# Transposed scores one step closer to their maxima, with the copy of the maxima between a unit's two heads

## The chip, the cores and the metric

The kernel runs on one NeuronCore of a Trainium2 chip. The metric is device time in microseconds (us) of one execution, lower is better. The core's engines run their own instruction streams and wait for each other by semaphores: TensorE (PE, its weight loads listed apart as PEld), VectorE (DVE), ScalarE (ACT), GpSimd (POOL) and SyncE (SP).

## What is computed

A decoder layer over x of shape (2, 256, 128) and a context of shape (2, 512, 128), in three parts, each followed by a residual sum and a layer norm:

```
x = layernorm(x + keep_top_half_else_zero(x flipped in time))        # a row router picks 128 of 256 rows
q, k, v = x @ Wq + bq, ctx @ Wk + bk, ctx @ Wv + bv                  # 16 heads of width 8
w = softmax(q @ k.T / sqrt(8));  x = layernorm(x + concat(w @ v) @ Wo + bo)
x = layernorm(x + shared_expert(x) + sum over the best 2 of 8 experts of sigmoid(logit) * expert(x))
expert(x) = (silu(x @ Wg.T) * (x @ Wu.T)) @ Wd.T                     # inner width 256
```

## The kernel before

Every engine's program is written out by hand. TensorE goes through numbered **steps** n. There are 2 batches of 16 heads; four heads make a **set** g (0 to 7), whose q and k are laid on four bands of 32 partitions (`q_band`, `k_band`), one band per head.

*Scores and maxima.* In step n (0 to 31) `scores(n)` (L1020) multiplies two heads of set n // 4, those of bands 2·jp and 2·jp + 1 with jp = n % 2, into one of the two PSUM buffers `ring`: two matmuls with 32 contracted rows each, so that each works in its own quarter of TensorE's rows. VectorE then takes the row maxima of both heads (L871). `scores(n)` waits until the reduction of step n - 2 is done.

*Maxima into the queries.* When the four reductions of a set are done, GpSimd splits the maxima in a high and a low part (L346, L347), TensorE adds them to the queries in PSUM (`max_rows`, L1063 and L1066), and ScalarE copies the result to `q_max` (L497). This is at `max_step(g)` = 4g + 5.

*Units.* The scores are then computed once more, transposed and with the maximum subtracted. A **unit** u (0 to 31) is two heads (bands 2·jp and 2·jp + 1 with jp = u % 2) by half of the 512 context rows: `scores_t(u)` (L1054) has four matmuls, two per head, and one head's two fill one PSUM bank. ScalarE takes the exponential of each bank (`exps`, L506) into `probs`. `unit_of(n)` says which unit stands in step n: 0, 1, 2 in steps 6, 7, 8, none in step 9, and u = n - 7 from step 10 to step 38.

*Probabilities by v.* `p_v` (L1078) works `PV_LAG` = 8 steps behind; it takes four heads at once, side by side in TensorE's columns. ScalarE copies its result from `o_bank` (`copy_o`, L515) once in eight steps.

*The bank ring.* Heads of units, `max_rows`, and single products (`SIDE`: rows of k and q laid on bands, the transposed x1, and others) pass through three PSUM banks `e_bank` in turn, in the order that `e_ring` writes. `take_slot` makes TensorE wait until the item three places back has been read. Items read by ScalarE are counted by `slot_act`, in the order in which ScalarE reads them.

*The chain of batch 0* (`CHAIN`, at the steps of `CHAIN_AT`): `oT` transposes the attention's outputs, VectorE divides (L745, L752), `hT` transposes back, `attn` multiplies with Wo (L1115), VectorE and GpSimd make the layer norm, `x2T` transposes it (L1124), `router` computes the experts' logits (L1134). VectorE's program after the maxima is, in this order: the chain's parts, `add_router_bias(0)` (L789), `silu_of(0)`, `hidden_of(0)`, `route(0)` (L795 to L807), `silu_of(1)` (L813), `hidden_of(1)` (L821), and so on for expert f.

*Experts.* From step `FIRST_EXPERT` = 40 on, each step has gate and up products of expert f + 2 (L1152, twelve matmuls) and the down product of expert f (L1169). `gate` of f waits until `silu_of(f - 2)` is done, `up` until `hidden_of(f - 2)` is. Gate and up of experts 0 and 1 stand in steps 36 to 39 (`EARLY_UP`). `keep_busy` (L923) is matmuls of ones whose result nobody reads; they stand where TensorE would otherwise pause.

Of the kernel before, what the change touches and what calls it, by code (L numbers as in the profile page):

```python
# [8 lines left out]
ACT = mybir.ActivationFunctionType  # L9
# [3 lines left out]
B, T, S, D = 2, 256, 512, 128  # L13
# [6 lines left out]
SCALE = 1.0 / float(np.sqrt(DH))  # L20
# [5 lines left out]
SETS = 4  # L26
# [5 lines left out]

STEPS_ATT = B * H
UNITS = B * H
PV_LAG = 8
E_BANKS = 3
FIRST_EXPERT = UNITS + PV_LAG

EARLY_UP = {36: (("gate", 0),), 37: (("up", 0),), 38: (("gate", 1),), 39: (("up", 1),)}
STEPS = FIRST_EXPERT + B * FFNS  # L40

LATE = 3


def max_step(g):
    return 4 * g + 5


def unit_of(n):

    u = n - 6 if n < 9 else n - 7
    return u if 0 <= u < UNITS and n != 9 else None

SIDE = {0: (("k0", 1),), 1: (("k0", 2),), 2: (("k0", 3), ("q0", 1)), 3: (("k1", 0), ("q0", 2)),
        4: (("k1", 1), ("k1", 2)), 5: (("k1", 3),), 8: (("q0", 3),), 9: (("x1T", 1),), 10: (("q1", 0),), 14: (("q1s", 0),),
        18: (("q1s", 1),)}

FILLED = (6, 7, 8)


CHAIN = ("oT", "hT", "attn", "x2T", "router")
CHAIN_AT = ((31, 32, 33, 35, 37), tuple(FIRST_EXPERT + f for f in (1, 2, 3, 5, 6)))


def e_ring():
# [11 lines left out]
SLOTS = e_ring()  # L80
# [2 lines left out]
BY_ACT = ("half", "max", "k0", "q0", "k1", "x1T", "q1", "q1s")  # L83


def taken_by_act(item):

    return sum(before[0] in BY_ACT for before in SLOTS[:SLOT_OF[item] + 1])


def decoder_layer(nc, x_rows, x_flip, row_router, ctx_t, wq_bq, wk_bk, wv, wo_wr, bv_bo_br, w_gate, w_up, w_down, out):
    ctx = ExitStack()
    with ctx:
# [305 lines left out]
        def _(act):  # L399
# [35 lines left out]
            def filled(item):  # L435
                act.wait_ge(slot_full, SLOT_OF[item] + 1)
                return slot_bank(item)
# [43 lines left out]
            def empty(item):  # L481

                kind, i = item
                src = filled(item)
                if kind in ("k0", "k1"):
                    band_of(int(kind == "k1"), i, src[:, :]).then_inc(slot_act, 1)
                elif kind == "q0":
                    nc.scalar.copy(q_band[:, 0, i, :], src[:, 0:T]).then_inc(slot_act, 1)
                elif kind == "q1s":
                    nc.scalar.copy(q_band[:, 1, 2 * i:2 * i + 2, :].rearrange("p s t -> p (s t)"), src[:, :]).then_inc(slot_act, 1)  # L490
# [5 lines left out]
                    act.wait_ge(slot_full, SLOT_OF[("half", 4 * g - 5, 1)] + 1)  # L496
                nc.scalar.copy(q_max[:, g % 2, :], src[:, 0:T]).then_inc(slot_act, 1)  # L497

            def exps(u):
                w, jp = u // 2, u % 2  # L500
                if w >= 3 and jp == 0:

                    act.wait_ge(pv_done, w - 2)
                for half in range(2):
                    src = filled(("half", u, half))
                    nc.scalar.activation(probs[:, w % 3, 2 * jp + half, :, :], src[:, :].rearrange("p (c t) -> p c t", c=2),  # L506
                                         ACT.Exp, scale=SCALE).then_inc(slot_act, 1)

            def copy_o(pair):

                act.wait_ge(pv_done, 4 * (pair + 1))
                if pair >= 2:

                    act.wait_ge(slot_full, SLOT_OF[("oT", 0)] + 1)
                nc.scalar.copy(o_sb[:, pair % 2, :], o_bank[:, 0:T]).then_inc(o_moved, 1)  # L515
# [49 lines left out]
            v_of(1)  # L565
            copy_q(0)
            for n in range(FIRST_EXPERT):
                if n in (17, 25, 33):
                    copy_o((n - 17) // 8)
                if unit_of(n) is not None:  # L570
                    exps(unit_of(n))
                if n == 0:
                    spread_weights()
                for item in SIDE.get(n, ()):
                    if item[0] == "x1T":
                        copy_x1t(1)
                    elif item[0] == "q1":
                        copy_q(1)
                    else:
                        empty(item)  # L580
                if n == 37:
                    tanh_of(0)
                for g in range(B * SETS):
                    if n == max_step(g):
                        q_max_of(g)
            exp_logits(0)
            copy_o(3)
            tanh_of(1)
            for f in range(B * FFNS):
                n = FIRST_EXPERT + f  # L590

# [327 lines left out]
        def _(pe):  # L919
# [164 lines left out]
            def chain_dst(kind, b):  # L1084
                if b == 0:
                    return take_slot((kind, 0)), slot_full
                if kind == "oT":

                    pe.wait_ge(slot_act, taken_by_act(SLOTS[-1]))
                return e_bank[2], chain_full  # L1090

            def outputs_transposed(b):
# [24 lines left out]

            def x2_transposed(b):
                dst, full = chain_dst("x2T", b)
                if b == 1:  # L1120
                    pe.wait_ge(attn_ready, 2)
                pe.wait_ge(x2_ready, b + 1)
                for t in range(TT):
                    last = nc.tensor.transpose(dst[:, P * t:P * t + P], x2[:, TT * b + t, :], ident[:, :])  # L1124
                last.then_inc(full, 1)
# [30 lines left out]
            def down(f):  # L1156
                e = f % FFNS
                pe.wait_ge(hidden_ready, f + 1)
                if f == 0:
                    pe.wait_ge(ld["wd"], 16)  # L1160
                    pe.wait_ge(slot_act, taken_by_act(SLOTS[-1]))
                elif 2 <= f < B * FFNS - 1:
                    if (f - 2) % FFNS == FFNS - 1:
                        pe.wait_ge(y_free, (f - 2) // FFNS + 1)
                    else:
                        pe.wait_ge(scaled_ready, f - 2 - (f - 2) // FFNS + 1)
                for t in range(TT):
                    for c in range(IC):
                        last = nc.tensor.matmul(rows_of(f, t), hidden[:, f % 2, c, P * t:P * t + P],  # L1169
                                                wd_sb[:, e, c, :], start=(c == 0), stop=(c == IC - 1))  # L1170
                    if f == B * FFNS - 1 and t == 0:
                        last.then_inc(first_rows_full, 1)
                last.then_inc(y_full, 1)

            def side(n, item):
                kind, i = item
                dst = take_slot(item)
                if kind in ("k0", "k1"):
                    if n > 3:
                        keep_busy(dst, 1)  # L1180
                    last = k_select_into(dst[:, :], int(kind == "k1"), i)
                elif kind == "q0":
                    last = q_select_into(dst[:, 0:T], 0, i)
                elif kind == "q1s":
                    for s in (2 * i, 2 * i + 1):
                        last = q_select_into(dst[:, T * (s % 2):T * (s % 2) + T], 1, s)
                elif kind == "x1T":
                    last = x1_transposed_into(dst, 1)
                elif kind == "q1":
                    last = q_proj_into(dst, 1)  # L1190
                last.then_inc(slot_full, 1)
# [84 lines left out]
```

## Time and profile before

| | us |
|---|---|
| median of 2 runs (122.83 to 123.16) | 122.99 |
| the profiled execution, its own time | 122.89 |
| its span in the trace | 121.2 |
| granted TensorE clock, mean | 0.998 of full |

Times in the trace count from the start of the span. The profiled execution's own time is 1.7 above its span. Matmuls are pipelined and their ends are modelled, so what a matmul costs the ones behind it is read from start to start, not from its length.

### The profile page before, as it was taken

The numbers are of one execution on the slowest core, as the hardware profiler recorded it, in microseconds if no ns is written. First come the engines' busy times: TensorE is split into PE (matmuls) and PEld (weight loads), VectorE is DVE, ScalarE is ACT, GpSimd is POOL, SyncE is SP. The second block draws the span as 40 slices with busy tenths as digits, with TensorE's granted clock in tenths as the row PEclk, the third lists the DMA queues.
The fourth block names the chain that finished last, engine by engine and source line by source line (L and its number), as shares of the span: only waits on it lengthen the run. The fifth ranks groups of instructions, "written<-read, shape, count | busy, mean of one in ns | idle before, by whom it ended". The sixth has DMA issues, their size and how long they took to land.

```text
span 121.2 us, 2687 instructions
## 1 busy us (share of the span) xinstructions
PE 112.1 (92%) x980; PEld 85.0 (70%) x980; DVE 92.5 (76%) x198; ACT 72.7 (60%) x159; POOL 50.5 (42%) x104
## 2 busy tenths in 40 slices
PE   5987999899999999999997999999999999999930
PEld 5935756576464645555453667999999999999920
DVE  6598599987888878988916357876896699965681
ACT  0295586776989988988777473545465515545200
POOL 7823031489789939568402000222434304432211
PEclk9999999999999999999999999999999999999999
DMA  1899930000000000000000000000000000100001
GB/s 38 230 425 405 416 137 5 0 0 0 0 3 5 3 0 5 0 0 5 0 0 0 5 0 0 0 0 5 0 0 0 8 3 0 43 0 0 5 0 43
DMA packets 2877, 5.43 MB, mean 45 GB/s; under 512 B 432, under 2 KB 2224, under 8 KB 2480
## 3 DMA queue, kind: packets, MB, share of 16 engines
q1 hardware_dynamic: 1568, 4.26, 9.2%
q10 hardware_dynamic: 1296, 0.99, 2.7%
q8 instruction: 8, 0.13, 0.5%
q14 instruction: 5, 0.04, 0.1%
HBM read 4.99 MB, written 0.26 MB: 43 GB/s over the span
## 4 chain that ended last, share of the span: by engine, by line
PE 78%; DVE 6%; issue 5%; DMA 4%; POOL 2%; ACT 1%; POOLq 1%; DVEq 0%
PE ring L1152 21%; PE o_bank L1078 14%; PE e_bank L1169 11%; PE ring L1020 9%; PE e_bank L1054 7%; DMA x_sb<-x_rows_dram 4%; PE e_bank L940 2%; PE e_bank L1063 2%; PE o_bank L923 1%; PE e_bank L941 1%; PE e_bank L945 1%; PE e_bank L1066 1%; PE e_bank L1115 1%; PE e_bank L977 1%; PE e_bank L923 1%
## 5 line engine op out<-in xcount | busy, mean ns | idle before, releaser
L871 DVE TENSOR_REDUCE neg_max<-ring 128x2 f32<-128x1024 f32 x32 | 38.2, 1222 | 5.4 <-PE ring L1020 5.1
L506 ACT ACTIVATE probs<-e_bank 128x512 f32<-128x512 f32 x64 | 34.3, 596 | 9.2 <-PE e_bank L1054 8.6
L396 POOL TENSOR_TENSOR x<-x,scaled 128x256 f32<-128x256 f32 x14 | 10.4, 745 | 30.0 <-ACT scaled L550 17.8
L1078 PE MATMUL o_bank<-probs,v_aug 128*32 128x256 f32 x256 | 20.2, 391 | 0.0
L1054 PE MATMUL e_bank<-q_max,k_band 32*128 32x256 f32 x128 | 18.7, 325 | 0.3 <-ACT q_max L497 0.3
L1169 PE MATMUL e_bank<-wd_sb,ctx_sb 128*128 128x128 f32 x140 | 18.3, 274 | 0.0
L1169 PEld LDWEIGHTS e_bank<-wd_sb,ctx_sb 128*128 128x128 f32 x140 | 17.0, 191 | 0.0
L1020 PE MATMUL ring<-k_band,q_band 32*128 32x512 f32 x64 | 16.0, 494 | 0.0
L813 DVE SCALAR_TENSOR_TENSOR silu<-tanh_sb,ring 128x512 f32<-128x512 f32 x18 | 12.3, 684 | 4.7 <-ACT tanh_sb L534 4.4
L821 DVE TENSOR_TENSOR ctx_sb<-ring,silu 128x512 f32<-128x512 f32 x18 | 12.5, 692 | 3.6 <-PE e_bank L1169 3.2
L550 ACT ACTIVATE scaled<-e_bank,weight 128x128 f32<-128x128 f32 x24 | 7.5, 364 | 11.8 <-PE e_bank L1169 11.8
L1054 PEld LDWEIGHTS e_bank<-q_max,k_band 32*128 32x128 f32 x128 | 12.5, 183 | 2.0 <-issue 0.9
L1020 PEld LDWEIGHTS ring<-k_band,q_band 32*128 32x128 f32 x64 | 5.9, 181 | 11.0 <-issue 8.7
L534 ACT ACTIVATE tanh_sb<-ring 128x512 f32<-128x512 f32 x18 | 10.8, 600 | 4.7 <-PE ring L1152 4.2
L1152 PE MATMUL ring<-x2t_hi,wg_hi 128*128 128x256 f32 x36 | 11.6, 323 | 0.0
L300 POOL TENSOR_TENSOR rstd<-var_eps,neg_half 128x2 f32<-128x2 f32 x5 | 3.6, 711 | 16.6 <-DVE var_eps L627 11.9
L1152 PE MATMUL ring<-x2t_hi,wu_hi 128*128 128x256 f32 x36 | 10.2, 282 | 0.0
L1152 PE MATMUL ring<-x2t_hi,wu_lo 128*128 128x256 f32 x36 | 10.1, 279 | 0.0
L1152 PE MATMUL ring<-x2t_lo,wu_hi 128*128 128x256 f32 x36 | 10.0, 279 | 0.0
L1152 PE MATMUL ring<-x2t_hi,wg_lo 128*128 128x256 f32 x36 | 10.0, 279 | 0.0
L1152 PE MATMUL ring<-x2t_lo,wg_hi 128*128 128x256 f32 x36 | 10.0, 279 | 0.0
L1078 PEld LDWEIGHTS o_bank<-probs,v_aug 128*32 128x32 f32 x256 | 5.1, 108 | 4.3 <-ACT probs L506 0.7
(174 smaller groups left out, 203.1 us busy)
## 6 DMA issues: line engine op xcount, KB each, us to landing
wg_sb<-w_gate_dram SPq DMA_DIRECT2D x1, 1152.0 KB, 8.7
wu_sb<-w_up_dram SPq DMA_DIRECT2D x1, 1152.0 KB, 11.0
wd_sb<-w_down_dram SPq DMA_DIRECT2D x1, 1152.0 KB, 13.3
ctx_sb<-ctx_t_dram ACTq DMA_DIRECT2D x2, 256.0 KB, 5.7
flip_sb<-x_flip_dram SPq DMA_DIRECT2D x2, 128.0 KB, 5.2
x_sb<-x_rows_dram ACTq DMA_DIRECT2D x1, 128.0 KB, 4.3
x_sb<-x_rows_dram SPq DMA_DIRECT2D x1, 128.0 KB, 5.5
out_dram<-x SPq DMA_DIRECT2D x1, 128.0 KB, 1.8
```

What stands on the lines that cost most here:

```text
L396: nc.gpsimd.tensor_tensor(x2_b, x2_b, scaled[:, m % 2, :], ALU.add).then_inc(added, 1)
L506: nc.scalar.activation(probs[:, w % 3, 2 * jp + half, :, :], src[:, :].rearrange("p (c t) -> p c t", c=2), ACT.Exp, scale=SCALE).then_inc( ...
L534: nc.scalar.activation(tanh_sb[:, f % 2, :], g_bank[f % 2], ACT.Tanh, scale=0.5).then_inc(tanh_done, 1)
L550: last = nc.scalar.activation(scaled[:, m % 2, D * t:D * t + D], y[:, D * t:D * t + D], ACT.Copy, scale=weight[:, b, t, e - 1:e])
L813: nc.vector.scalar_tensor_tensor(out=silu2[:, f % 2, :], in0=tanh_sb[:, f % 2, :], scalar=1.0, in1=g_bank[f % 2], op0=ALU.add, op1=ALU.mul ...
L821: nc.vector.tensor_tensor(hidden[:, f % 2, :, :].rearrange("p c t -> p (c t)"), u_bank[f % 2], silu2[:, f % 2, :], ALU.mult).then_inc(hidd ...
L871: nc.vector.tensor_reduce(neg_max[:, g, t, 2 * jp:2 * jp + 2], ring[n % 2][:, :, :], AX.X, ALU.max, negate=True).then_inc(maxima, 1)
L1020: last = nc.tensor.matmul(dst[:, jj, :], q_band[band, b, s, P * t:P * t + P], k_band[band, b, s, :], start=True, stop=True, tile_position= ...
L1054: last = nc.tensor.matmul(dst[:, T * cc:T * cc + T], k_band[band, b, s, P * c:P * c + P], q_max[band, g % 2, :], start=True, stop=True, ti ...
L1078: last = nc.tensor.matmul(o_bank[32 * j:32 * j + 32, 0:T], v_aug[:, b, 2 * cp + cc, 4 * I_OF[s] + j, :], probs[:, w % 3, j, cc, :], start= ...
L1152: last = nc.tensor.matmul(dst[f % 2][:, T * c:T * c + T], w[:, e, P * c:P * c + P], x[:, b, :], start=(k == 0), stop=(k == 2))
L1169: last = nc.tensor.matmul(rows_of(f, t), hidden[:, f % 2, c, P * t:P * t + P], wd_sb[:, e, c, :], start=(c == 0), stop=(c == IC - 1))
```

## The change

`unit_of` brings the units one step forward: units 0 to 3 stand in steps 5 to 8, none in step 9, and u = n - 6 from step 10 to step 37. `max_step(0)` becomes 4 and the others stay at 4g + 5, so the first unit that reads a set's maxima stands in the step after them and no longer two steps after. `PV_LAG` becomes 7, `FIRST_EXPERT` 39; `p_v` stays one step behind a unit's second head. `x2T` moves from step 35 to 36, `router` from 37 to 38, and gate and up of experts 0 and 1 to steps 37 and 38. ScalarE reads a set's maxima between the two heads of the unit of that step, and the count that others wait for is written by a new function `act_order`. Three `keep_busy` matmuls are added ahead of `x2T` of batch 0, and one ahead of a k product of the first steps goes.

```diff
-PV_LAG = 8
+PV_LAG = 7
-EARLY_UP = {36: (("gate", 0),), 37: (("up", 0),), 38: (("gate", 1),), 39: (("up", 1),)}
+EARLY_UP = {37: (("gate", 0),), 38: (("up", 0), ("gate", 1), ("up", 1))}
 def max_step(g):
-    return 4 * g + 5
+    return 4 if g == 0 else 4 * g + 5
 def unit_of(n):
-    u = n - 6 if n < 9 else n - 7
+    u = n - 5 if n < 9 else n - 6
-SIDE = {0: (("k0", 1),), 1: (("k0", 2),), 2: (("k0", 3), ("q0", 1)), 3: (("k1", 0), ("q0", 2)),
-        4: (("k1", 1), ("k1", 2)), 5: (("k1", 3),), 8: (("q0", 3),), 9: (("x1T", 1),), 10: (("q1", 0),), 14: (("q1s", 0),),
-        18: (("q1s", 1),)}
+SIDE = {0: (("k0", 1),), 1: (("k0", 2),), 2: (("k0", 3), ("q0", 1)), 3: (("k1", 0), ("q0", 2)), 4: (("k1", 1),), 5: (("k1", 2),),
+        7: (("q0", 3),), 9: (("k1", 3),), 10: (("x1T", 1),), 11: (("q1", 0),), 14: (("q1s", 0),), 18: (("q1s", 1),)}
-FILLED = (6, 7, 8)
+FILLED = (5, 6, 7)
-CHAIN_AT = ((31, 32, 33, 35, 37), tuple(FIRST_EXPERT + f for f in (1, 2, 3, 5, 6)))
+CHAIN_AT = ((31, 32, 33, 36, 38), tuple(FIRST_EXPERT + f for f in (1, 2, 3, 5, 6)))
+def act_order():
+    items = []
+    for n in range(FIRST_EXPERT):
+        unit, maxima = unit_of(n), [("max", g) for g in range(B * SETS) if max_step(g) == n]
+        side = [item for item in SIDE.get(n, ()) if item[0] in BY_ACT]
+        if unit is None:
+            items += side + maxima
+        else:
+            items += [("half", unit, 0)] + maxima + [("half", unit, 1)] + side
+    return items
...
-                if n in (17, 25, 33):
+                if n in (16, 24, 32):
...
-                if unit_of(n) is not None:
-                    exps(unit_of(n))
+                unit, sets = unit_of(n), [g for g in range(B * SETS) if max_step(g) == n]
+                if unit is not None:
+                    exps(unit, 0)
+                    for g in sets:
+                        q_max_of(g)
+                    exps(unit, 1)
...
-            tanh_of(1)                       # stood behind exp_logits(0) and copy_o(3)
+            tanh_of(1)                       # now ahead of them
...
             def x2_transposed(b):
+                if b == 0:
+                    keep_busy(dst, 3)
...
-                    if n > 3:
+                    if 3 < n < 6:
                         keep_busy(dst, 1)
```

ScalarE around the maxima of sets 2 and 3, steps 12 to 18, before (`probs` is the exponential of one head's bank, so a unit is two of them; L490 lays two rows of q on bands):

```order
L497 CAST q_max<-e_bank 128x256
L506 ACTIVATE probs<-e_bank 128x512 x2
L490 CAST q_band<-e_bank 128x512
L506 ACTIVATE probs<-e_bank 128x512 x4
L515 COPY o_sb<-o_bank 128x256
L506 ACTIVATE probs<-e_bank 128x512 x2
L497 CAST q_max<-e_bank 128x256
```

and after:

```order
L512 CAST q_max<-e_bank 128x256
L520 ACTIVATE probs<-e_bank 128x512 x3
L505 CAST q_band<-e_bank 128x512
L520 ACTIVATE probs<-e_bank 128x512 x2
L529 COPY o_sb<-o_bank 128x256
L520 ACTIVATE probs<-e_bank 128x512 x3
L512 CAST q_max<-e_bank 128x256
```

The copy of the maxima now has one head of its step's unit behind it, and the copy of `o_bank` stands one step earlier.

TensorE in the last steps of the attention, from `x2T` of batch 0 to the first expert step, before (L1152 with `wg` is gate, with `wu` is up; of each product's rows the first stands):

```order
L1124 MATMUL e_bank<-ident,x 128x128 x2
L1054 MATMUL e_bank<-q_max,k_band 128x256 x4
L1078 MATMUL o_bank<-probs,v_aug 32x256 x4
L1152 MATMUL ring<-x2t_hi,wg_hi 128x256
...
L1054 MATMUL e_bank<-q_max,k_band 128x256 x4
L1078 MATMUL o_bank<-probs,v_aug 32x256 x4
L1134 MATMUL e_bank<-wor_sb,x2t 128x8 x2
L1152 MATMUL ring<-x2t_hi,wu_hi 128x256
...
L1054 MATMUL e_bank<-q_max,k_band 128x256 x4
```

and after:

```order
L941 MATMUL e_bank<-all_one 128x128 x3
L1144 MATMUL e_bank<-ident,x 128x128 x2
L1072 MATMUL e_bank<-q_max,k_band 128x256 x4
L1096 MATMUL o_bank<-probs,v_aug 32x256 x4
L1172 MATMUL ring<-x2t_hi,wg_hi 128x256
...
L1096 MATMUL o_bank<-probs,v_aug 32x256 x4
L1154 MATMUL e_bank<-wor_sb,x2t 128x8 x2
L1096 MATMUL o_bank<-probs,v_aug 32x256 x4
L1172 MATMUL ring<-x2t_hi,wg_hi 128x256
```

One unit stands behind `x2T` where there were three, and the router (L1154) stands behind gate and up of both early experts (all left out between) instead of behind the first gate. VectorE's and GpSimd's programs are the same instructions in the same order.

## Rows read from the trace of the kernel before

**Rows 1.** The page: the chain that ended last, by engine.

```profile
PE 78%; DVE 6%; issue 5%; DMA 4%; POOL 2%; ACT 1%; POOLq 1%; DVEq 0%
```

**Rows 2.** Windows of 4 us: length, busy of each engine, clock, DMA share, GB/s.

```profile
52.00:56.00 4.00, 4.00 (x51) 2.15 (x47) 3.80 (x4) 3.44 (x8) 2.63 (x7) 1.00 0.00 0
116.00:120.00 4.00, 0.02 (x1) 0.00 (x0) 2.21 (x9) 0.00 (x0) 0.70 (x1) 1.00 0.05 14
```

**Rows 3.** Timeline (start, length, what) of step 7: scores and unit 1.

```profile
25.20 0.50 PE L1020 MATMUL ring<-k_band,q_band 32*128 32x512 f32 x2
25.30 0.42 PEld L1054 LDWEIGHTS e_bank<-q_max,k_band 32*128 32x128 f32 x4
25.54 0.40 PE L1054 MATMUL e_bank<-q_max,k_band 32*128 32x256 f32 x4
25.86 0.71 PE L923 MATMUL o_bank<-all_one 128*128 128x128 f32 x4
```

**Rows 4.** Timeline, TensorE, steps 25 to 29 of the steady part.

```profile
50.12 0.49 PE L1020 MATMUL ring<-k_band,q_band 32*128 32x512 f32 x2
...
50.59 0.39 PE L1063 MATMUL e_bank<-q_band,ident_r 128*128 128x256 f32 x1
...
51.08 0.64 PE L1078 MATMUL o_bank<-probs,v_aug 128*32 128x256 f32 x8
...
51.65 0.49 PE L1020 MATMUL ring<-k_band,q_band 32*128 32x512 f32 x2
...
52.89 0.49 PE L1020 MATMUL ring<-k_band,q_band 32*128 32x512 f32 x2
...
52.90 0.50 PE L1054 MATMUL e_bank<-q_max,k_band 32*128 32x256 f32 x4
...
53.93 0.50 PE L1020 MATMUL ring<-k_band,q_band 32*128 32x512 f32 x2
...
55.18 0.50 PE L1020 MATMUL ring<-k_band,q_band 32*128 32x512 f32 x2
```

**Rows 5.** Timeline, ScalarE, step 25: both heads, then the maxima.

```profile
50.76 1.08 ACT L506 ACTIVATE probs<-e_bank 128x512 f32<-128x512 f32 x2
...
51.73 0.38 ACT L497 CAST q_max<-e_bank 128x256 fp32r<-128x256 f32 x1
```

**Rows 6.** Timeline, TensorE: the starts of steps 10, 13 and 17.

```profile
29.70 0.50 PE L1020 MATMUL ring<-k_band,q_band 32*128 32x512 f32 x2
...
33.58 0.49 PE L1020 MATMUL ring<-k_band,q_band 32*128 32x512 f32 x2
...
39.31 0.50 PE L1020 MATMUL ring<-k_band,q_band 32*128 32x512 f32 x2
```

**Rows 7.** Timeline from `oT` of batch 0 to the first expert steps.

```profile
59.00 0.66 PE L1098 MATMUL e_bank<-ident,o_sb 128*128 128x128 f32 x4
...
66.68 0.41 PE L1124 MATMUL e_bank<-ident,x 128*128 128x128 f32 x2 [0.82 <-DVE x L633]
...
69.93 0.61 PE L1134 MATMUL e_bank<-wor_sb,x2t 128*128 128x8 f32 x4
...
70.58 0.24 DVE L789 TENSOR_TENSOR logits<-e_bank,bias_sb 128x8 f32<-128x8 f32 x2 [2.24 <-PE e_bank L1134]
...
73.04 0.17 DVE L795 TENSOR_SCALAR e_one<-e_neg 128x16 f32<-128x16 f32 x1 [0.50 <-ACT e_neg L528]
...
74.85 0.39 PE L1152 MATMUL ring<-x2t_hi,wg_hi 128*128 128x256 f32 x1
...
75.25 0.18 DVE L807 TENSOR_TENSOR weight<-prob,top 128x16 f32<-128x16 f32 x1
...
75.89 0.69 DVE L813 SCALAR_TENSOR_TENSOR silu<-tanh_sb,ring 128x512 f32<-128x512 f32 x1 [0.47 <-ACT tanh_sb L534]
...
76.26 0.98 PEld L1169 LDWEIGHTS e_bank<-wd_sb,ctx_sb 128*128 128x128 f32 x8
...
77.15 0.19 PEld L1152 LDWEIGHTS ring<-x2t_hi,wg_hi 128*128 128x128 f32 x1
```

More of the change, by code:

```diff
@@ L83 @@
 BY_ACT = ("half", "max", "k0", "q0", "k1", "x1T", "q1", "q1s")
+def act_order():
[8 more added lines that the diff above has]
+    return items
+ACT_ORDER = act_order()
 def taken_by_act(item):
-    return sum(before[0] in BY_ACT for before in SLOTS[:SLOT_OF[item] + 1])
+    return ACT_ORDER.index(item) + 1
 def decoder_layer(nc, x_rows, x_flip, row_router, ctx_t, wq_bq, wk_bk, wv, wo_wr, bv_bo_br, w_gate, w_up, w_down, out):
@@ L497, in q_max_of, with exps @@
                 nc.scalar.copy(q_max[:, g % 2, :], src[:, 0:T]).then_inc(slot_act, 1)
-            def exps(u):
+            def exps(u, half):
                 w, jp = u // 2, u % 2
-                if w >= 3 and jp == 0:
+                if w >= 3 and jp == 0 and half == 0:
                     act.wait_ge(pv_done, w - 2)
[L504 to L507, printed above, removed]
+                src = filled(("half", u, half))
+                nc.scalar.activation(probs[:, w % 3, 2 * jp + half, :, :], src[:, :].rearrange("p (c t) -> p c t", c=2),
+                                     ACT.Exp, scale=SCALE).then_inc(slot_act, 1)
             def copy_o(pair):
@@ L567, in _ @@
             for n in range(FIRST_EXPERT):
-                if n in (17, 25, 33):
-                    copy_o((n - 17) // 8)
-                if unit_of(n) is not None:
-                    exps(unit_of(n))
+                if n in (16, 24, 32):
+                    copy_o((n - 16) // 8)
+                unit, sets = unit_of(n), [g for g in range(B * SETS) if max_step(g) == n]
[4 more added lines that the diff above has]
+                    exps(unit, 1)
                 if n == 0:
@@ L580, in _ @@
                         empty(item)
+                if unit is None:
+                    for g in sets:
+                        q_max_of(g)
                 if n == 37:
                     tanh_of(0)
-                for g in range(B * SETS):
-                    if n == max_step(g):
-                        q_max_of(g)
+            tanh_of(1)
             exp_logits(0)
             copy_o(3)
-            tanh_of(1)
             for f in range(B * FFNS):
@@ L1087, in chain_dst @@
                 if kind == "oT":
-                    pe.wait_ge(slot_act, taken_by_act(SLOTS[-1]))
+                    pe.wait_ge(slot_act, len(ACT_ORDER))
                 return e_bank[2], chain_full
@@ L1160, in down @@
                     pe.wait_ge(ld["wd"], 16)
-                    pe.wait_ge(slot_act, taken_by_act(SLOTS[-1]))
+                    pe.wait_ge(slot_act, len(ACT_ORDER))
                 elif 2 <= f < B * FFNS - 1:
```

## The prediction

> **What bounds the kernel now.** I read the chain that ended last first, then windows of 4 us, then the timeline of TensorE step by step. 78% of the chain is TensorE's own work [rows 1]. In the steady part of the attention VectorE is at 3.80 of 4.00 and ScalarE at 3.44 [rows 2], so these two follow closely, but they are not what a step waits for: the reductions take 3.80 of 4.00, and TensorE's step is what makes them come late. What the reader is to see is how long a step is and what is in it. Steps 25 to 28 take 1.53, 1.24, 1.04 and 1.25, together 5.06 [rows 4]. Step 25 in pieces: scores and unit 0.47, maxima 0.49, `p_v` 0.57. Step 27 is the clean one, 1.04: here the unit's matmuls start 0.01 behind the scores (52.90 behind 52.89), both pairs run side by side, and the two together cost 0.47. Steps 26 and 28 have 0.2 more: the unit's second head waits for a bank that ScalarE has not read. So the attention is TensorE's own matmuls plus small waits for banks; behind it the experts are TensorE back to back.
>
> **Part 1: which rows of the array a unit shares with the scores.** `scores(n)` uses the bands of jp = n % 2, a unit those of jp = u % 2. Before, u = n - 7 from step 10 on: one is even where the other is odd, so the four bands are four different quarters of the array. Only in steps 6 to 8 was u = n - 6, with both on the same two bands. The trace has such a step, step 7 [rows 3]: the scores start at 25.20, the unit's first matmul at 25.54, the next work at 25.86. That is 0.66 for the two, against 0.44 to 0.47 side by side: **0.22 more**. After the change u = n - 6 holds from step 10 to step 31, so 22 steps become like step 7, and steps 5 to 8 become side by side. The words of the change don't tell this; the two formulas do.
>
> A set of four steps then has 4 x (0.66 + 0.57) + 0.49 = 5.41 of TensorE's work, against 5.06 measured, in which about 0.5 was waiting for banks. The waits of steps 26 and 28 are covered by the 0.34 that a unit now starts behind its scores, so the set grows by 0.35 and not by 4 x 0.22 = 0.88. In sets with rows of q the set before is 5.73 [rows 6], 0.67 more than the other, and it becomes 5.41 + 0.67 = 6.08. Four sets (steps 13 to 28): +1.4. Steps 29 to 31: before from 55.18 to 59.00 = 3.82 [rows 4, 7], after 3 x 1.23 + 0.49 = 4.18: +0.36. Steps 10 to 12: before 33.58 - 29.70 = 3.88 [rows 6]; after three steps of 1.23, the q product that stands there today (3.88 less three steps of 1.04 and about 0.1 of waits, 0.63) and the transposes of x1 (an estimate, 0.2) make 4.52: +0.64. Together **+2.4**. VectorE's reductions, 1.22 each, still fit in such steps.
>
> The row shows one thing more: the unit's weight loads start at 25.30, while the scores of the same bands are in the array [rows 3]. The Trainium skill, "TensorE: Matmul & The Clock Gate", Part 3, The mechanism, says that weight loads overlap with matmuls in flight only where the row group differs. By that the load would come behind the scores and each of the 22 steps would cost 0.11 more than step 7 does. The trace has the load ahead, so the row decides and this is only a rival below.
>
> **Part 2: the copy of the maxima between the heads.** Before, ScalarE takes both heads in 1.08 and then the copy, which starts 1.61 behind the step's start [rows 4, 5]. After, the first head starts about 0.12 later than before, at 0.76; the maxima are full at about 1.27 (0.66 for scores and unit, then the same 0.6 from L1063 on that stands between 50.59 and the copy's readiness); copy to 1.65, second head from there to about 2.24. The copy is early enough: the next step starts at 0.66 + 0.49 + 0.57 = 1.72, and its unit can't start before 1.72 + 0.34 anyway, so TensorE does not wait for `q_max`. But behind the copy stands the second head, and its bank is the one that the next step's second head needs: free at 2.29, wanted at 1.95 to 2.05. The load and two matmuls then end at 2.29 + 0.43 = 2.72 instead of 2.38: **0.34** in each of the steps 14, 18, 22, 26, 30: 1.7. No row shows this wait by itself. Its lower bound is 0 (the second head of step 26 already waits about 0.24 today, and is hidden if ScalarE's starts move up), its upper bound one copy with its handing over, 0.38 + 0.21 = 0.59, so 0 to 3.0 in all; I take 0.34, as the sum of the rows gives it. The copy of `o_bank` now stands in steps 16 and 24, where `p_v` follows 0.66 behind the start instead of 0.96: 0.1 each, 0.2. Together **+1.9**.
>
> **Part 3: steps 4 to 9.** A unit more stands in them. Unit 3 runs beside scores, so it costs nearly nothing; `p_v` adds 0.57. Units 0 to 2 get side by side: -0.66; the transposes of x1 leave (-0.2), one `keep_busy` leaves (-0.24). Against that the first unit waits for the maxima longer, since the copy comes out of a shorter step, and ScalarE has k1 still between the heads: +0.5 to 0.7 of waits. The sum is between -0.3 and +0.3; I take **+0.1** at the start of step 10. This is where the unit more is won for free.
>
> So `oT` starts at 59.0 + 0.1 + 2.4 + 1.9 = 63.4 instead of 59.0, with one unit more behind it.
>
> **Part 4: from `oT` to the experts**, times from its start, before against after. The layer norm's chain is unchanged: before, `x2T` starts at 7.68 after 0.82 of waiting [rows 7]. After, one unit and `p_v` (1.01) more stand ahead, and three `keep_busy` (six passes; four are modelled at 0.71 [rows 3], which is about 0.16 a pass, 0.96): 7.68 - 0.82 + 1.01 + 0.96 = 8.8. The wait of 0.82 is gone, but the filler, which stands ahead of the wait, is paid in full, since x2 was ready at about 7.5. A gate or up is 0.71 (74.85 to 76.26 for both), a down 0.89 (to 77.15) [rows 7]. Then come the transposes 0.34, the last unit with `p_v` 1.0, a gate of 0.9 (its first matmul fills the array anew) and three further products of 0.72, `p_v` 0.5, router 0.45, `p_v` 0.55: gate of expert 2 could start at 14.75, against 15.85 before (74.85) [rows 7]: 1.1 won. It can't. VectorE's order is logits, silu 0, hidden 0, route, silu 1; the router now comes at 13.75 instead of 10.9, logits are done 0.9 behind it (70.82 behind 69.93 [rows 7]), 14.7; silu 0 takes 0.69, and **gate 2 waits until 15.45**. Hidden 0 is done at 16.15, the routing takes 2.4 (73.04 to 75.43 [rows 7]), so until 18.5, silu 1 until 19.25. Gate 3, for which TensorE would be ready at 15.45 + 1.42 + 0.89 = 17.76, **starts at 19.25**; before it was 77.15, that is 18.15 [rows 7]. Together **+1.1** from `oT` to gate 3: a step less, paid back by 0.7 and 1.5 of waiting for VectorE. Before, the routing ran while two units and three products were still to come, and silu 1 at 75.89 was early. From gate 3 on TensorE is back to back with the same work, and nothing is won or lost; ScalarE's table and copies stay beside it.
>
> TensorE pauses of 1.5 don't move the clock: the window from 116 has it idle at 1.00 [rows 2].
>
> **Sum.** 0.1 + 2.4 + 1.9 + 1.1 = +5.5, from the profiled execution's 122.89: **128.4**. The median of the runs is 122.99, 0.1 beside it, and the forecast is not shifted for that.
>
> **Rivals.** (a) *The copy between the heads costs nothing*: Part 2 is only the 0.2, or nothing. 126.5. For it: steps 26 and 28 have waits for banks now, and they may be the same time. Chance 0.22. (b) *Sharing rows costs nothing here*, the end on the other side: the unit's matmuls start within 0.02 of the scores though they use the same bands, the copy then has 0.2 more room as well, and only Parts 3 and 4 are left: 122.89 + 0.1 + 1.1 = 124.1, not slower by what a measurement of this kernel can tell from no change (about 2%). It decides at the first steps from 10 on: below 0.1 of distance it is this. Against it speaks step 7. Chance 0.12. (c) *The tail wins instead of losing*: units one step earlier clear the banks' waits (0.5 a set, of which VectorE's 4 x 1.22 leaves 0.17), with the 0.82 ahead of `x2T` gone and the router's waits hidden. 122.89 - 0.9 - 0.8 - 0.8 = 120.4. Chance 0.04. (d) *The weight loads don't run ahead*: 22 x 0.11 = 2.4 more, 130.8. Chance 0.05; step 7 has them ahead. This is the case of the rule named in Part 1.
>
> **Chances and range.** The forecast has 0.57. Its own bounds are Part 2 from 0.2 to 3.2 and Part 4 from 0 to 1.5: 126 to 129.9. Slower by over 2% (above 125.4) are the forecast, (a) and (d): 0.84. Within 2%: (b), 0.12. Faster by over 2%: (c), 0.04. Without (b), (c) and (d) 0.21 would be left out, so the range takes (b) in and ends at the forecast's upper bound: 124.1 to 129.9.
>
> **What would show it.** Part 1: in each step from 10 to 31 the unit's matmuls start 0.34 behind the scores, and a plain step is 1.23. Part 2: in steps 14, 18, 22, 26, 30 the second head starts 0.3 behind the first, and a set is 5.7 long. Part 3: step 10 at 29.8. Part 4: `x2T` without a wait, gate 2 and gate 3 with 0.7 and 1.5 ahead of them released by VectorE's silu. I am wrong if a plain step stays at 1.04 to 1.25 in mean, or if silu 0 is done before the router.

## The result, and the profile after

The changed kernel takes 128.22 us (median of 11 runs, 127.99 to 128.73), the kernel before 122.83 to 123.16 in four of the ten runs beside it. The ratio is 1.042, interval 1.040 to 1.044: **slower by 4.2%**. In its other six runs the kernel before took 127.24 to 128.21; in later comparisons such runs of it had a mean granted clock of 0.937 to 0.947 instead of 0.986 to 1.000, so the ratio and all ratios below leave them out (the second question below is about them). The profiled execution is 128.23, its span 126.5 instead of 121.2: +5.3.

The chain of the changed kernel, from its page, beside [rows 1]:

```profile
PE 76%; DVE 8%; issue 5%; ACT 3%; DMA 3%; POOL 1%; POOLq 1%; DVEq 0%
```

TensorE still makes most of it, but ScalarE has grown from 1% to 3% and VectorE from 6% to 8%. The two steps about one set's maxima, against [rows 4, 5] (timeline of step 25, which holds them, and of step 26; start, length, what):

```profile
53.51 0.50 PE L1038 MATMUL ring<-k_band,q_band 32*128 32x512 f32 x2
53.62 0.42 PEld L1072 LDWEIGHTS e_bank<-q_max,k_band 32*128 32x128 f32 x4
53.85 0.40 PE L1072 MATMUL e_bank<-q_max,k_band 32*128 32x256 f32 x4
...
54.18 0.39 PE L1081 MATMUL e_bank<-q_band,ident_r 128*128 128x256 f32 x1
54.28 0.60 ACT L520 ACTIVATE probs<-e_bank 128x512 f32<-128x512 f32 x1 [0.46 <-PE e_bank L1072]
...
54.66 0.64 PE L1096 MATMUL o_bank<-probs,v_aug 128*32 128x256 f32 x8
54.77 0.37 ACT L512 CAST q_max<-e_bank 128x256 fp32r<-128x256 f32 x1
55.04 0.60 ACT L520 ACTIVATE probs<-e_bank 128x512 f32<-128x512 f32 x1
...
55.23 0.50 PE L1038 MATMUL ring<-k_band,q_band 32*128 32x512 f32 x2
...
55.57 0.62 PE L1072 MATMUL e_bank<-q_max,k_band 32*128 32x256 f32 x4
...
56.12 0.64 PE L1096 MATMUL o_bank<-probs,v_aug 128*32 128x256 f32 x8
...
56.69 0.50 PE L1038 MATMUL ring<-k_band,q_band 32*128 32x512 f32 x2
...
57.03 0.39 PE L1072 MATMUL e_bank<-q_max,k_band 32*128 32x256 f32 x4
...
57.36 0.64 PE L1096 MATMUL o_bank<-probs,v_aug 128*32 128x256 f32 x8
...
57.93 0.50 PE L1038 MATMUL ring<-k_band,q_band 32*128 32x512 f32 x2
```

Each unit starts 0.34 behind its scores (53.85, 55.57, 57.03), where step 27 of before had 0.01. Step 27, with no maxima about it, is 57.93 - 56.69 = 1.24 instead of 1.04. Step 26 is 1.46: its unit starts on time, but its four matmuls end late, because the second head's bank is read from 55.04 to 55.64; `p_v` follows 0.89 behind the step's start instead of 0.67.

The new wait for `o_bank`, timeline of step 24:

```profile
51.91 0.50 PE L1038 MATMUL ring<-k_band,q_band 32*128 32x512 f32 x2
...
52.42 0.38 ACT L529 COPY o_sb<-o_bank 128x256 f32<-128x256 f32 x1
...
52.94 0.64 PE L1096 MATMUL o_bank<-probs,v_aug 128*32 128x256 f32 x8 [0.30 <-ACT o_sb L529]
```

Behind the attention, timeline from `oT` to gate 3, against [rows 7]:

```profile
63.65 0.66 PE L1116 MATMUL e_bank<-ident,o_sb 128*128 128x128 f32 x4
...
71.58 0.94 PE L941 MATMUL e_bank<-all_one 128*128 128x128 f32 x6
...
72.35 0.38 PE L1144 MATMUL e_bank<-ident,x 128*128 128x128 f32 x2
...
77.26 0.61 PE L1154 MATMUL e_bank<-wor_sb,x2t 128*128 128x8 f32 x4
...
77.91 0.24 DVE L807 TENSOR_TENSOR logits<-e_bank,bias_sb 128x8 f32<-128x8 f32 x2 [3.92 <-PE e_bank L1154]
78.07 0.68 DVE L831 SCALAR_TENSOR_TENSOR silu<-tanh_sb,ring 128x512 f32<-128x512 f32 x1
...
78.89 0.36 PE L1172 MATMUL ring<-x2t_hi,wg_hi 128*128 128x256 f32 x1 [0.45 <-DVE silu L831]
...
81.58 0.18 DVE L825 TENSOR_TENSOR weight<-prob,top 128x16 f32<-128x16 f32 x1
81.68 0.68 DVE L831 SCALAR_TENSOR_TENSOR silu<-tanh_sb,ring 128x512 f32<-128x512 f32 x1
...
82.51 0.35 PE L1172 MATMUL ring<-x2t_hi,wg_hi 128*128 128x256 f32 x1 [1.05 <-DVE silu L831]
```

`x2T` no longer waits; the filler (L941) stands directly ahead of it. VectorE idles 3.92 for the router's result at 77.91, and the first silu, the routing and the second silu then follow each other; gate 2 and gate 3 wait for the two silus.

Where the 5.3 lies, by the starts of the same places (in us):

| | step 10 | `oT` | `x2T` | gate 3 | end | step 10 to `oT` | `oT` to gate 3 |
|---|---|---|---|---|---|---|---|
| before | 29.70 | 59.00 | 66.65 | 77.15 | 121.2 | 29.30 | 18.15 |
| after | 29.61 | 63.64 | 72.24 | 82.48 | 126.5 | 34.03 | 18.84 |

The starts are those of TensorE's first row at each place, a weight load where one comes first. So +4.73 is in steps 10 to 31 and +0.69 from `oT` to gate 3; steps 0 to 9 and everything from gate 3 on are the same within 0.1.

### The profile page after: what moved, and what is told of

Same layout as the page of the kernel before. It is cut to its first block, busy times and chain, and to the rows that moved or that the text cites. A ratio compares the mean times of both kernels' runs of the same rounds, so it can differ in the third digit from the quotient of the medians.

```text
span 126.5 us, 2695 instructions
## 1 busy us (share of the span) xinstructions
PE 116.4 (92%) x984; PEld 89.0 (70%) x984; DVE 92.9 (73%) x198; ACT 73.6 (58%) x159; POOL 50.5 (40%) x104
## 4 chain that ended last, share of the span: by engine, by line
PE 76%; DVE 8%; issue 5%; ACT 3%; DMA 3%; POOL 1%; POOLq 1%; DVEq 0%
PE ring L1172 18%; PE o_bank L1096 13%; PE e_bank L1189 10%; PE ring L1038 10%; PE e_bank L1072 8%; DMA x_sb<-x_rows_dram 3%; PE e_bank L958 2%; PE e_bank L1081 2%; ACT probs L520 2%; PE e_bank L941 1%; PE e_bank L959 1%; PE o_bank L941 1%; PE e_bank L963 1%; DVE silu L831 1%; PE e_bank L1084 1%
## 5 line engine op out<-in xcount | busy, mean ns | idle before, releaser
L889 DVE TENSOR_REDUCE neg_max<-ring 128x2 f32<-128x1024 f32 x32 | 38.8, 1223 | 9.2 <-PE ring L1038 9.1
L520 ACT ACTIVATE probs<-e_bank 128x512 f32<-128x512 f32 x64 | 35.3, 596 | 10.4 <-PE e_bank L1072 10.1
L1072 PE MATMUL e_bank<-q_max,k_band 32*128 32x256 f32 x128 | 15.8, 296 | 0.3 <-ACT q_max L512 0.3
L1072 PEld LDWEIGHTS e_bank<-q_max,k_band 32*128 32x128 f32 x128 | 13.5, 183 | 2.8 <-ACT q_max L512 0.6
L941 PE MATMUL e_bank<-all_one 128*128 128x128 f32 x42 | 7.7, 350 | 1.3 <-DVE all_one L656 1.3
```

What stands on the lines that cost most here:

```text
L889: nc.vector.tensor_reduce(neg_max[:, g, t, 2 * jp:2 * jp + 2], ring[n % 2][:, :, :], AX.X, ALU.max, negate=True).then_inc(maxima, 1)
L941: nc.tensor.matmul(dst[:, 0:P], all_one[:, 0:P], all_one[:, 0:P], start=True, stop=True)
L1072: last = nc.tensor.matmul(dst[:, T * cc:T * cc + T], k_band[band, b, s, P * c:P * c + P], q_max[band, g % 2, :], start=True, stop=True, ti ...
```

## The experiments

The first question is where the 5.3 comes from. The theory: rows of the array shared by scores and unit (some 2.3), the copies on ScalarE (some 2.4), and the router behind the early products (0.7). Rivals: the order of ScalarE's copy is what costs, or the filler ahead of `x2T`. The second question is why the kernel before has runs 4.5 above its usual ones.

**e1_swap.** From step 10 on, scores take the pair of bands that the unit of the step doesn't use. The line stands twice, in VectorE's program and in TensorE's.

```diff
-                g, t, jp = n // 4, n // 2 % 2, n % 2
+                g, t, jp = n // 4, n // 2 % 2, (n + (n >= 10)) % 2
```

> The changed kernel, but from step 10 on the scores take the other two heads of their set in each step (bands of jp = (n + 1) % 2, the maxima's places with them), so that a unit again has other quarters of the array than the scores of its step. Theory (units share the scores' rows): the unit's matmuls start within 0.02 of the scores, a plain step is 1.04 to 1.25 instead of 1.23, and about 2.4 of the 5.3 come back: 125.8, up to 126.5 if the waits for banks in steps 14, 18, 22, 26, 30 grow where the shared rows now cover them. Rival (the closer maxima and the tail cost it all, the shared rows are hidden by VectorE and ScalarE): 128.2 as it is.

Measured 126.26 (125.96 to 126.32), ratio 1.028, interval 1.026 to 1.030. The timeline of its steps 26 and 27:

```profile
53.56 0.50 PE L1038 MATMUL ring<-k_band,q_band 32*128 32x512 f32 x2
...
53.57 0.99 PE L1072 MATMUL e_bank<-q_max,k_band 32*128 32x256 f32 x4
...
54.06 0.29 PEld L1072 LDWEIGHTS e_bank<-q_max,k_band 32*128 32x128 f32 x2 [0.20 <-ACT probs L520]
...
55.06 0.50 PE L1038 MATMUL ring<-k_band,q_band 32*128 32x512 f32 x2
...
55.07 0.50 PE L1072 MATMUL e_bank<-q_max,k_band 32*128 32x256 f32 x4
```

Units start 0.01 behind the scores again and the plain steps are 1.01. But step 26 stays at 1.50: its unit starts 0.33 sooner, and its second head then waits until 54.06. Step 10 to `oT` is 32.08, 1.95 less than after. Sharing is a cost of its own, but where TensorE waits for ScalarE anyway, it hides part of the wait.

**e6_before_shared.** The same line in the kernel before, where it makes units and scores share their bands: that part of the change alone.

> The kernel before with the shared rows alone: from step 10 on the scores take the other two heads of their set, so that a unit has the same quarters of the array as the scores of its step; nothing else is changed. Theory (the shared rows cost what Part 1 of the prediction says): plain steps 1.23, the unit's matmuls 0.34 behind the scores, a set 0.35 longer, and 1.9 to 2.5 more at the transposes of the outputs, which is the end: 124.9 to 125.5. Rival (it costs only together with the closer maxima): 122.9.

Measured 125.15 (124.95 to 125.45), ratio 1.019, interval 1.017 to 1.020. Plain steps are 1.23 to 1.25 and step 10 to `oT` is 31.61: **+2.31 of the +4.73 is the sharing**; taking it away from the changed kernel (e1) gave back 1.95 of these, as the steps behind the maxima then wait longer. Its step 26 is 1.23, without a wait for a bank.

**e3_copylast.** In the changed kernel the copy of the maxima stands behind both heads, as before.

```diff
-            items += [("half", unit, 0)] + maxima + [("half", unit, 1)] + side
+            items += [("half", unit, 0), ("half", unit, 1)] + side + maxima
...
                     exps(unit, 0)
-                    for g in sets:
-                        q_max_of(g)
                     exps(unit, 1)
...
+                for g in sets:
+                    q_max_of(g)
```

> The changed kernel, but ScalarE copies a set's maxima behind both heads of the unit, as before the change. Theory (the second head's bank comes free late in steps 14, 18, 22, 26, 30, 0.23 each): that wait goes, but q_max is ready about 0.5 later, at 2.2 behind the step's start where the next unit could start at 2.06, so 0.14 comes in its place: 127.7. Rival (the place between the heads is what keeps q_max off the path): each of five steps waits 0.4 to 0.5 for q_max, 129.3.

Measured 127.97 (127.6 to 128.05), ratio 1.042, interval 1.040 to 1.044: nothing that can be measured, and step 10 to `oT` is 33.83, only 0.2 less. The timeline of its step 26 (the scores are L1035 here, the unit L1069, `p_v` L1093):

```profile
54.68 0.50 PE L1035 MATMUL ring<-k_band,q_band 32*128 32x512 f32 x2
...
54.70 0.38 ACT L512 CAST q_max<-e_bank 128x256 fp32r<-128x256 f32 x1
...
55.13 0.51 PE L1069 MATMUL e_bank<-q_max,k_band 32*128 32x256 f32 x4
...
55.57 0.64 PE L1093 MATMUL o_bank<-probs,v_aug 128*32 128x256 f32 x8
```

`p_v` is again 0.89 behind the start. The wait has changed its name and not its length: now the unit waits for `q_max` (0.45 behind its scores), and with the copy between the heads it waited for the second head. The work between the maxima and the next unit is one copy and one exponential in either order. So the order is not what costs, which leaves the one step of distance; e8 and e12 below bear on that.

**e5_nofill.** The changed kernel without `keep_busy(dst, 3)` ahead of `x2T`.

> The changed kernel without the three keep_busy matmuls ahead of the transposes of x2. Theory (they are paid in full, since x2 is ready by then): 0.66 less, from 71.58 to 72.24 in the trace of the changed kernel, so 127.5. Rival (TensorE waits for x2 there instead, or its clock falls): 128.2 or more.

Measured 127.7 (127.6 to 127.78), ratio 1.039, interval 1.037 to 1.041: 0.5 less than after. Ahead of `x2T` the filler costs 0.66 (7.94 behind `oT` instead of 8.60), and 0.5 of it reach gate 3.

**e2_router.** The router stands behind the first up product and no longer behind all four.

```diff
+                        if part == ("up", 0):
+                            router(0)
...
-                        if n == at:
+                        if n == at and kind is not router:
```

> The changed kernel, but the router of batch 0 stands behind the up product of expert 0 (step 38), ahead of gate and up of expert 1, and not behind them. Theory (VectorE's order makes silu 0 and the routing wait for the router): logits come 1.9 earlier, gate 2 and gate 3 start without a wait for silu, and the 0.45 and 1.05 of waiting go: 126.7. Rival (TensorE's waits there are made by something else, such as ScalarE's tanh, or come back at a later gate): 127.6 to 128.2.

Measured 126.01 (125.76 to 127.14), ratio 1.028, interval 1.022 to 1.033, and 2.1 less of span, from `oT` to gate 3 16.80 against 18.84. VectorE's rows, timeline:

```profile
75.72 0.24 DVE L807 TENSOR_TENSOR logits<-e_bank,bias_sb 128x8 f32<-128x8 f32 x2 [1.75 <-PE e_bank L1154]
...
79.57 0.68 DVE L831 SCALAR_TENSOR_TENSOR silu<-tanh_sb,ring 128x512 f32<-128x512 f32 x1
```

Both waits for silu are gone, 0.45 and 1.05. The expectation counted those 1.5 and was too small: from `oT` to gate 2 it is 0.73 less than after and from gate 2 to gate 3 1.31 less (2.31 against 3.62). At both places the distance shrank by about 0.3 more than the row of the wait says, so what a stop costs is read from start to start, and the idle time in brackets tells less; what makes the other 0.3 is not shown.

**e7_swap_router.** Both edits, e1 and e2.

> The changed kernel with both the other heads for the scores from step 10 on and the router behind the up product of expert 0. Theory (the two costs are apart, one in steps 10 to 31, one behind them): 128.2 less 2.3 less 2.1, 123.9. Rival (one hides the other): 125 or more.

Measured 124.16 (123.98 to 124.33), ratio 1.010, interval 1.008 to 1.011: the two add up.

**e8_mended.** Both, without the filler, and with the copy last.

> The same as the one before, without the three keep_busy, and with the copy of the maxima behind both heads again: the step less of the change alone. Theory: 123.9 less 0.66, and the second head's waits of 0.5 to 0.6 in five steps, which stand where the shared rows had covered them, become a wait for q_max of 0.3: 122.2 to 122.6, so 0.3 to 0.8 below the kernel before. Rival (a step less brings nothing, TensorE's work is the same): 123.2.

Measured 123.61 (123.5 to 124.05), ratio 1.006, interval 1.005 to 1.008: missed by 1 to 1.4, and also above the 123.2 of the rival. Except for the copy of `o_bank`, all that was known to be lost was taken away, and the kernel is still slower than before. Timeline of its step 26:

```profile
53.50 0.50 PE L1035 MATMUL ring<-k_band,q_band 32*128 32x512 f32 x2
53.56 0.38 ACT L512 CAST q_max<-e_bank 128x256 fp32r<-128x256 f32 x1
...
53.99 0.30 PEld L1069 LDWEIGHTS e_bank<-q_max,k_band 32*128 32x128 f32 x4 [0.31 <-ACT q_max L512]
...
54.99 0.50 PE L1035 MATMUL ring<-k_band,q_band 32*128 32x512 f32 x2
```

The step is 1.49 and `oT` is 31.97 behind step 10, still 2.7 more than before, where the unit behind the maxima had a step more. Of these, 0.7 are in steps 10 to 12, into which the transposes of x1 moved from step 9, and 2.0 in steps 13 to 31. The tail, 16.34 from `oT` to gate 3, gives back 1.8. Its step 26, with the copy behind both heads, is as long as that of e1 (1.50), with the copy between them: here too the order changes nothing.

**e12_lag8.** The changed kernel with `PV_LAG` back at 8 and 40 steps before the experts: `copy_o` stands a step later, and gate and up of expert 1 come in step 39, behind the router.

```diff
-PV_LAG = 7
+PV_LAG = 8
-EARLY_UP = {37: (("gate", 0),), 38: (("up", 0), ("gate", 1), ("up", 1))}
+EARLY_UP = {37: (("gate", 0),), 38: (("up", 0),), 39: (("gate", 1), ("up", 1))}
-                if n in (16, 24, 32):
-                    copy_o((n - 16) // 8)
+                if n in (17, 25, 33):
+                    copy_o((n - 17) // 8)
```

> The changed kernel with PV_LAG = 8 and 40 steps again: units stay one step closer to the maxima, p_v does not, so that the copy of o_bank stands in steps 17 and 25 as before; gate and up of expert 1 go to step 39, which puts the router ahead of up of expert 0. Theory (with p_v closer, it waits for the copy of o_bank in steps 16 and 24, 0.37 each): the transposes of the outputs start 0.7 earlier than in the changed kernel, and with the 2.1 of the router the whole is 125.3. Rival (the 0.37 comes from ScalarE being late, and goes into the next unit): 126.0 as with the router alone.

Measured 125.33 (125.13 to 125.45), ratio 1.021, interval 1.019 to 1.022. Steps 16 and 24 are 1.24 and 1.23 instead of 1.60: the wait for `o_sb` is gone from the list of waits, 0.7 in these two steps; steps 17 and 25 are 0.06 longer each, so that step 10 to `oT` is 33.45, 0.6 less. Step 26 is 1.47, as in the changed kernel (1.46): with `p_v` at its old distance the unit alone, one step closer to the maxima, still makes that step 0.2 longer than in e6. `oT` to gate 3 is 17.38. The kernel is 2.9 below the changed one, but 2.2 of that is what the earlier router alone gave (e2, 126.01). Against e2, which has the same order of router and experts, the step of `PV_LAG` is worth 0.7: the step that `PV_LAG` 7 saves is won only on paper.

**e9_before_tail.** The kernel before with only the changed kernel's later `x2T` and router, and with its early products in steps 37 to 39.

```diff
-EARLY_UP = {36: (("gate", 0),), 37: (("up", 0),), 38: (("gate", 1),), 39: (("up", 1),)}
+EARLY_UP = {37: (("gate", 0),), 38: (("up", 0),), 39: (("gate", 1), ("up", 1))}
-CHAIN_AT = ((31, 32, 33, 35, 37), ...
+CHAIN_AT = ((31, 32, 33, 36, 38), ...
```

> The kernel before with its units and p_v where they were, but the transposes of x2 in step 36 and the router in step 38 ahead of up of expert 0, gate of expert 0 in step 37, gate and up of expert 1 in step 39. Theory (of the change only the later transposes of x2 win, since a unit then stands where TensorE waited 0.82 for the layer norm, and the router is early enough for VectorE): 122.9 less 0.8, 122.1. Rival (silu 0 and the routing wait for the router again, as in the changed kernel, or p_v waits in the last step): 122.9 or more.

Measured **122.05** (121.84 to 122.18), ratio 0.994, interval 0.992 to 0.996: less than both kernels, though by 0.6% only. Its timeline, against [rows 7]:

```profile
66.72 0.44 PE L1124 MATMUL e_bank<-ident,x 128*128 128x128 f32 x2
...
70.29 0.61 PE L1134 MATMUL e_bank<-wor_sb,x2t 128*128 128x8 f32 x4
...
74.05 0.39 PE L1152 MATMUL ring<-x2t_hi,wg_hi 128*128 128x256 f32 x1
```

`x2T` starts where it did, but a unit with its `p_v` stands in front of it instead of 0.82 of idling. Gate 2 is 0.8 sooner.

**e4_before_again.** The kernel before, word for word.

> The kernel before, unchanged, to see its times again: 123.0 in four and 127.2 to 128.2 in six of its ten runs so far. Theory 1 (TensorE's clock is granted lower for a stretch in those of 127.6, as TensorE waits 0.8 ahead of the transposes of x2): the mean clock of such a run is about 0.96 or lower. Theory 2 (something else, such as the loads at the start): the clock stays at 0.99 and the span alone is longer.

Measured 122.9 as the median of 10 runs, ratio 1.000, interval 0.999 to 1.001; two of the ten were at 127.24 and 128.69, with a mean granted clock of 0.946 and 0.938, the other eight at 0.988 to 0.999. So the clock is lower in such runs, as the first theory said; these numbers don't show where it falls.

**e10_before_fill.** The kernel before with `keep_busy(dst, 3)` ahead of its waiting `x2T`.

> The kernel before with the three keep_busy ahead of the transposes of x2, and nothing else. Theory (they stand in the wait of 0.82 and are shorter, 0.66): 122.9, no change, and the runs of 127 to 129 stay as frequent as they are, so they have nothing to do with this wait. Rival (the wait is what sends a run there): none of its runs is above 124.

Measured 122.74 as the median of 12 runs, ratio 0.999, interval 0.998 to 1.001. None of the 12 was above 123.01; of 17 runs of the kernel before beside it two were at 127.4. So the time is as the theory had it, and no run is above 124, as the rival had it. But by two in 17 none in 12 is no rare thing, so this alone shows nothing.

**e11_wait_for_x2.** The changed kernel with `x2T` back in step 35 and without its filler, so that TensorE waits for the layer norm as before.

```diff
-CHAIN_AT = ((31, 32, 33, 36, 38), ...
+CHAIN_AT = ((31, 32, 33, 35, 38), ...
-                if b == 0:
-                    keep_busy(dst, 3)
```

> The changed kernel without the keep_busy and with the transposes of x2 in step 35 again, so that TensorE waits there for the layer norm as in the kernel before, 0.4 to 0.6. Theory (a wait moved, no work moved: what is waited there is not lost twice, since gate 2 and gate 3 wait for the router anyway): 127.6 to 128.2. Second question: some runs of the kernel before are 4.5 to 6 above its others, and none of 55 runs of kernels without this wait is. Theory: the wait is what makes them, and some of these runs are at 132 or more. Rival: none is.

Measured 129.65 as the median of 8 runs, four of them from 128.46 to 128.89 (mean granted clock 0.989 to 0.995) and four from 130.41 to 131.75 (0.964 to 0.984); ratio 1.049, interval 1.047 to 1.051, for the first four. The profiled execution is 130.41, at 0.984. Its TensorE about `x2T` (L1142), timeline:

```profile
71.54 0.41 PE L1142 MATMUL e_bank<-ident,x 128*128 128x128 f32 x2 [0.82 <-DVE x L651]
...
73.26 0.76 PE L1072 MATMUL e_bank<-q_max,k_band 32*128 32x256 f32 x4 [0.30 <-DVE x2t L796]
73.95 1.08 PE L1096 MATMUL o_bank<-probs,v_aug 128*32 128x256 f32 x8
74.96 0.58 PE L1170 MATMUL ring<-x2t_hi,wg_hi 128*128 128x256 f32 x1
```

and windows of the same stretch (length, busy of PE, PEld, DVE, ACT, POOL, granted clock, DMA share, GB/s):

```profile
72.00:73.00 1.00, 0.95 (x12) 0.33 (x12) 0.97 (x3) 0.53 (x2) 0.00 (x0) 1.00 0.00 0
73.00:74.00 1.00, 0.74 (x8) 0.52 (x12) 0.20 (x1) 0.56 (x2) 0.00 (x0) 0.67 0.00 0
74.00:75.00 1.00, 1.00 (x11) 0.19 (x9) 0.00 (x0) 0.96 (x2) 0.00 (x0) 0.50 0.07 16
75.00:76.00 1.00, 1.00 (x9) 1.00 (x6) 0.00 (x0) 0.13 (x1) 0.00 (x0) 0.50 0.00 0
76.00:77.00 1.00, 1.00 (x7) 1.00 (x7) 0.00 (x0) 0.35 (x1) 0.00 (x0) 0.63 0.00 0
77.00:78.00 1.00, 1.00 (x11) 1.00 (x10) 0.00 (x0) 0.25 (x1) 0.00 (x0) 1.00 0.00 0
```

Behind the two waits, 0.82 and 0.30, the granted clock goes from 1.00 to 0.50, that is from 2.4 to 1.2 GHz, and comes back in the window from 76. The same `p_v` takes 1.08 instead of 0.64. From `oT` to gate 3 it is 20.80 against 18.84. The changed kernel, whose `x2T` waits for nothing, has 1.00 there. So has the kernel before, in the trace of [rows 7], behind the same wait of 0.82 but with no second one behind it:

```profile
64.00:68.00 4.00, 3.18 (x36) 1.43 (x34) 2.43 (x11) 2.60 (x5) 0.72 (x1) 1.00 0.00 0
68.00:72.00 4.00, 4.00 (x44) 2.90 (x40) 1.42 (x6) 2.40 (x6) 0.00 (x0) 1.00 0.01 4
```

So the wait of 0.82 is not always followed by the fall, and no run tests whether the second wait is what matters. The expectation was that what is waited is not lost twice, 127.6 to 128.2. It missed even in the four faster runs, of which no trace exists: they are 1.0 above e5, whose `x2T` stands a step later. Of the slower four, none reached the 132 that the theory had named.

## Why the prediction was right or wrong

**The forecast of the changed kernel** was 128.4, the runs say 128.22. Its terms, each against the trace:

- *Part 1, sharing rows, +2.4.* Shown by e1 and e6. A plain step is 1.23 to 1.25, units are 0.34 behind the scores, the four sets of e6 are +1.46 (said +1.4), steps 29 to 31 +0.38 (+0.36), steps 10 to 12 +0.47 (+0.44 without the transposes of x1). The transposes were put at 0.2; they take 0.36 (`x1T` at 30.30, the next work at 30.66), and steps 10 to 12 of after are 0.43 longer than those of e6. The part was 0.3 too small. Weight loads of the same bands do run ahead: 53.62, while the scores of 53.51 are in the array. The Trainium skill, "TensorE: Matmul & The Clock Gate", Part 3, The mechanism, has them overlap only where the row group differs; the trace disagrees with that sentence here as it did in [rows 3], and rival (d) fell. The same section also lets a load run ahead into the background weight buffer, and these rows don't speak against that.
- *Part 2, +1.9.* The sum held (after 2.0, as the steps of after against those of e6), its terms did not. **The term of 0.34 behind each set's maxima was mis-sized**: it is 0.22, five times 1.1 instead of 1.7, because the second head ends at 2.13 behind its step's start and not at 2.24. **The copy of `o_bank`, 0.1 each, was mis-sized too**: 0.36 each (1.60 against 1.24), 0.7 instead of 0.2, since `p_v` waits for all of the copy and its handing over. The steps with the maxima bring the other 0.2. And the copy's place, after which the part was named, is not the cause: e3 moved it back and won 0.2.
- *Part 3, steps 4 to 9, +0.1.* -0.09.
- *Part 4, from `oT` to gate 3, +1.1.* +0.69. The mechanism is the one described, and e2 shows it. Its stages, from `oT`: `x2T` 8.60 (said 8.8; the filler was put at 0.96 and takes 0.66), gate 2 15.22 (15.45; the router stands at 13.62 and not at 13.75, and silu 0 starts 0.81 behind it, before the logits' rows have ended at 0.89), gate 3 18.84 (19.25). The rows of the two waits say 0.45 and 1.05 where 0.7 and 1.5 were named; measured by e2 from start to start they cost 0.73 and 1.31.

That the sum came within 0.2 is in part luck. Part 1 was 0.3 too small and Part 4 0.4 too large, Part 3 0.2 too large, and in Part 2 a term 0.6 too large met one 0.5 too small. The prediction's own bounds are added up wrongly as well: from 122.89 its terms make 125.6 to 130.1, not 126 to 129.9. With 128.22 measured this changes nothing.

**The step that failed is the base**: "The median of the runs is 122.99, 0.1 beside it, and the forecast is not shifted for that." Two runs don't show how a kernel's times lie. Beside the changed kernel six of ten executions of the kernel before were at 127.24 to 128.21, its median there is 127.28, and against that median the change is worth 0.9 and not 5.2. In all later comparisons together 10 of its 62 runs were so. The forecast said nothing of it, though "TensorE pauses of 1.5 don't move the clock" stood there from a single window.

What is behind those runs is only partly settled. Their clock is shown (0.937 to 0.947). An estimate from these means: over spans of 125.5 to 127.2, with half the clock as the lower level, TensorE was at that level for 13 to 16 us. By the same working the lowest mean of its usual runs, 0.986, makes 3.4, and in every kept trace of a usual run the lower level stands only behind TensorE's last matmul, where it costs nothing. e11's trace has 3.4 in the middle and a mean of 0.984. So one fall like that of e11 would not make the runs of 127 to 129. That a short wait ahead of `x2T` can be followed by half the clock is shown in e11's trace. Of the kernels whose `x2T` doesn't wait or has the filler ahead (after, e1, e2, e3, e5, e7 to e10, e12) none of some 60 runs was in such a group, one of e2 stood 1.0 above the next, at a clock of 0.999. But no trace of the kernel before in such a run exists, e6 has the same wait and was at 124.95 to 125.45 in all four runs, and the share of such runs differed from one set of runs to the next (6 of 10, 3 of 23, 4 of 11, 2 of 17, 1 of 11). So where in the kernel before its clock falls, and whether the wait of 0.82 starts it, is open.

## What to carry over

Before a consumer is moved closer to its producer, write down everything that its new place lines it up with: here a formula of the step number put it on the same rows of the array as its neighbour, and that cost as much as the closeness itself. A step saved in a hand-written schedule is won only if the engine that was one step ahead (ScalarE's copy here) still is, and what a short engine gave is easily lost in the order of another's queue (the router behind four products). Of a change in parts, try each part alone: one of them, the later `x2T` and router with the products behind them, was worth 0.8 us to the kernel before.

## What the runs showed of the hardware

- Two pairs of matmuls on the same two row quarters follow each other at 0.34, on different quarters at 0.01. A plain step of two scores and one unit is 1.23 where they share and 1.01 where they don't (e1), 0.22 more. Over 22 steps e6 shows 2.3 us and not 4.8, as in some steps a wait for a bank goes in exchange.
- TensorE's clock fell to 1.2 GHz for about 3.4 us behind waits of only 0.82 and 0.30, with 1.4 between them (e11). Behind waits of 0.45 and 1.05 in the changed kernel, with 2.6 between them, it stayed at full, windows of the changed kernel:

```profile
76.00:84.00 8.00, 6.50 (x59) 5.32 (x58) 5.75 (x17) 2.70 (x6) 0.73 (x1) 1.00 0.00 0
```

How long a wait is doesn't tell by itself what the clock will do; the granted clock behind it has to be read, and in more than one execution: e11 gave two groups of four runs from the same instructions.
